# Experts: the low parts of the down matrices move from VectorE to GpSimd

## The diff under test

The low parts of the down matrices (index 2) of the 15 routed sets are made in GpSimd's program, between the fetch of rows and the store of outputs of a unit; the first two of them come one after the other in the first round. The low parts of the up matrices and of the shared expert stay on VectorE. `w_ready` becomes four counters, one for each raw buffer.

```diff
-        w_loaded, w_hi_ready, w_ready = m.sems("w_loaded", RAW), m.sem("w_hi_ready"), m.sem("w_ready")
+        w_loaded, w_hi_ready, w_ready = m.sems("w_loaded", RAW), m.sem("w_hi_ready"), m.sems("w_ready", RAW)
...
+        def wait_ready(eng, n):
+            eng.wait_ge(w_ready[n % RAW], n // RAW + 1)
+
         def load(sp, n):
             w, i = mats[n]
             if n >= RAW:
-                sp.wait_ge(w_ready, n - RAW + 1)
+                wait_ready(sp, n - RAW)
...
-        def low(dve, w, i):
+        def low(eng, w, i):
+
             n = nth[w, i]
-            dve.wait_ge(w_hi_ready, n + 1)
-            dve.tensor_tensor(w_lo[i][:, w % 2, :, :], raw[n % RAW][:, :, :], as_f32(w_hi[i][:, w % 2, :, :]),
-                              ALU.subtract).then_inc(w_ready, 1)
+            eng.wait_ge(w_hi_ready, n + 1)
+            eng.tensor_tensor(w_lo[i][:, w % 2, :, :], raw[n % RAW][:, :, :], as_f32(w_hi[i][:, w % 2, :, :]),
+                              ALU.subtract).then_inc(w_ready[n % RAW], 1)
...
             for u in range(SHARED, UNITS):
                 if u + XS < UNITS:
                     load_rows(u + XS)
+                if u == SHARED:
+                    low(pool, 1, 2)
+                if u - 2 < SETS:
+                    low(pool, u - 2, 2)
                 store_rows(u)
...
-            pool.wait_ge(w_ready, len(mats))
+            for n in range(len(mats) - RAW, len(mats)):
+                wait_ready(pool, n)
...
-                if 1 <= u - 2 < SETS:
-                    low(dve, u - 2, 2)
...
-                    pe.wait_ge(w_ready, nth[w, i] + 1)
+                    wait_ready(pe, nth[w, i])
...
-                pe.wait_ge(w_ready, nth[w, 2] + 1)
+                wait_ready(pe, nth[w, 2])
```

## What the kernel has to compute

```python
scores = softmax(xt @ gate_w.T)
top_vals, top_idx = lax.top_k(scores, 2)
combine = sum(one_hot(top_idx, 8) * top_vals[..., None], axis=1)
for each expert e:
    h = silu(xt @ W1[e] + B1[e]) * (xt @ W3[e] + B3[e])
    y += combine[:, e, None] * (h @ W2[e] + B2[e])
z = silu(xt @ sw1 + sb1) * (xt @ sw3 + sb3) @ sw2 + sb2
return y + z
```

## The kernel as it stood

| | |
|---|---|
| time, median of 3 runs | 1842.01 us (1841.67 to 1845.07) |
| profiled execution | 1842.62 us, span 1840.9 us |
| granted TensorE clock, mean | 0.936 |
| TensorE (PE) busy | 1630.5 us, 89% |
| VectorE (DVE) busy | 953.4 us, 52% |
| ScalarE (ACT) busy | 655.3 us, 36% |
| GpSimd (POOL) busy | 259.2 us, 14% |

### One profiled run, no edit

One profiled execution on the slowest core, in us unless ns is written; L12 is line 12 of the kernel. 1 busy time (PEld: TensorE's weight loads), 2 busy tenths in 40 slices (PEclk: granted clock), 3 DMA queues, 4 the chain that ended last, 5 costly groups with the idle time before them and its releaser, 6 DMA issues. The chain is left out here.

```text
span 1840.9 us, 31104 instructions
## 1 busy us (share of the span) xinstructions
PE 1630.5 (89%) x13037; PEld 1251.2 (68%) x13037; DVE 953.4 (52%) x1635; ACT 655.3 (36%) x970; POOL 259.2 (14%) x174
## 2 busy tenths in 40 slices
PE   6997868999747999999999999999977999995877
PEld 3455645666546887878787888878765777772555
DVE  3235555766443555556554646465446835524555
ACT  2223333665322343525253334434244222221232
POOL 0003113000130000000000000000002433323741
PEclk9998978999868999999999999999987999996788
DMA  9952064878342120303021221213003221215400
GB/s 347 374 172 92 13 248 172 312 284 290 113 156 72 37 73 19 91 1 91 19 73 37 55 55 44 66 28 86 2 2 126 81 95 67 70 36 167 146 14 24
DMA packets 91356, 195.49 MB, mean 106 GB/s; under 512 B 11201, under 2 KB 46657, under 8 KB 82898
## 3 DMA queue, kind: packets, MB, share of 16 engines
q1 hardware_dynamic: 87538, 181.45, 30.3%
q0 software_dynamic: 3680, 12.06, 2.0%
HBM read 182.47 MB, written 11.01 MB: 105 GB/s over the span
## 5 line engine op out<-in xcount | busy, mean ns | idle before, releaser
L1745 PE MATMUL cross_ps_r<-cross_T_hi,kv_wk_hi 128*128 128x400 f32 (+1 forms) x512 | 185.3, 362 | 16.3 <-ACT cross_keys L1556 10.6
L1639 DVE CUSTOM_DVE_ANT_0 cross_pr<-cross_ps_s,cross_mask 128x400 f32<-128x400 f32 (+2 forms) x256 | 134.6, 570 | 91.8 <-PE cross_ps_s L1765 91.4
L1745 PE MATMUL cross_ps_r<-cross_T_lo,kv_wk_hi 128*128 128x400 f32 (+1 forms) x512 | 178.0, 348 | 0.0
L1745 PE MATMUL cross_ps_r<-cross_T_hi,kv_wk_lo 128*128 128x400 f32 (+1 forms) x512 | 177.6, 347 | 0.0
L1754 PE MATMUL cross_ps_r<-kv_wv_hi,cross_T_hi 128*128 128x512 f32 (+1 forms) x416 | 170.0, 409 | 0.0
L1754 PE MATMUL cross_ps_r<-kv_wv_lo,cross_T_hi 128*128 128x512 f32 (+1 forms) x416 | 163.9, 394 | 0.0
L1556 ACT ACTIVATE cross_keys<-cross_ps_r,cross_bk 128x400 f32<-128x400 f32 (+1 forms) x128 | 76.1, 596 | 246.4 <-PE cross_ps_r L1745 246.4
L1754 PE MATMUL cross_ps_r<-kv_wv_hi,cross_T_lo 128*128 128x512 f32 (+1 forms) x416 | 163.7, 393 | 0.0
L1575 ACT ACTIVATE cross_pT<-cross_ps_r 128x512 f32<-128x512 f32 (+1 forms) x192 | 92.3, 514 | 159.3 <-PE cross_ps_r L1777 158.6
L1629 DVE TENSOR_TENSOR cross_vals<-cross_ps_r,cross_bv 128x512 f32<-128x512 f32 (+1 forms) x104 | 71.6, 689 | 144.1 <-PE cross_ps_r L1754 141.5
L1777 PE MATMUL cross_ps_r<-all_ident,cross_pr 128*128 128x128 f32 (+1 forms) x832 | 120.3, 283 | 14.7 <-DVE cross_pr L1655 9.2
(11 more groups left out here) (326 smaller groups left out, 3164.8 us busy)
## 6 DMA issues: line engine op xcount, KB each, us to landing
moe_raw<-in_w SPq DMA_DIRECT2D x48, 1024.0 KB, 6.3
ctx_raw_T<-in_ctxT SPq DMA_DIRECT2D x24, 1024.0 KB, 14.1
kv_raw_T<-in_ctxT SPq DMA_DIRECT2D x48, 400.0 KB
ctx_rows_first<-in_ctxN SPq DMA_DIRECT2D x8, 1024.0 KB, 9.7
att_raw_v<-in_a_wv SPq DMA_DIRECT2D x8, 1024.0 KB, 5.9
att_raw_o<-in_a_wo SPq DMA_DIRECT2D x16, 512.0 KB, 4.5
kv_raw_T<-in_ctxT SPq DMA_DIRECT2D x16, 402.0 KB
cross_mask<-in_mask SPq DMA_DIRECT2D x16, 400.2 KB, 4.9
```

Of the source, the lines that this page charges most:

```text
L1639: dve.tensor_tensor_reduce(pr[:, h, cols], ps_s[:, h, 0:CHV[c]], neg[:, cols], 1.0, LOW, ALU.add, ALU.max, cmax[:, h, c:c + 1]).then_inc(m ...
L1745: mm = pe.matmul(ps_r[:, at, 0:CHW[c]], w, t, start=(k == 0 and n == 0), stop=(k == KT - 1 and n == 2))
```

## Timing with the edit

The kernel now needs 0.61% more time.

The changed kernel took 1854.93 us (median of 6 runs, 1848.54 to 1861.41), the kernel before beside it 1843.76 us (6 runs, 1841.67 to 1847.15). The ratio is 1.0061, with a 95% interval of 1.0033 to 1.0088: slower by 0.6%, some 11 us.

What follows compares the result with a forecast made beforehand. From unit 7 on, TensorE's work plus a short wait for rows, fetched after an earlier unit's store, was taken as the bound. Gain and loss nearly cancel at 0 to +2 us: 1842.01 + 1 = 1843 us, range 1835 to 1853 us.

Steps and rivals of the forecast that it cites:

- the way: Down matrix's weight buffer is released about 2.5 us later; its next matrix bunches with the following one, still in time for ScalarE.
- VectorE's time: VectorE is no limit in routed units: 15 low parts, 34 us, come off it, none on the path of the end.
- GpSimd has the room: GpSimd's low part, 4.77 us, starts behind the fetch and ends before the next store, so its own transfers are not delayed.
- about 12 us: Time from the end of GpSimd's low part, near 404.4 us, to the next store.
- the forecast end at 404.4 us: End of GpSimd's low part that starts at about 399.6 us, behind the fetch issued at 398.58 us.
- I take the two as nearly even: 0 to +2 us.: Less traffic during a fetch of rows against a later tail of the weights: net 0 to +2 us.
- a gain: Less traffic while a fetch is in flight; at strongest, waits fall from 10.4 to about 6 us, time near 1837 us.
- a loss: A later tail of the weights, as the delayed matrix bunches with one nearer the next fetch of rows; no separate size.
- upper case: Every other fetch of rows costs a 3.28 us wait: waits of 24 us, 14 us more, 1856 us.

## Afterwards

### Why the prediction was wrong

The prediction was 1843 us, 1835 to 1853 us; the time was 1854.93 us, 0.61% above the kernel before (interval 0.33 to 0.88%), outside the range and slower where no change was forecast.

- **The cause.** The raw buffer of a down matrix is free only when its low part is there. GpSimd needs 4.6 us for it, where VectorE needed 2.3 us. The load that this sets free goes out 2.2 us later and stands 2.2 us ahead of the next load instead of 4 us. The two pile up in the transfer engines and are still being moved when GpSimd's store and fetch of rows come. In the microsecond behind the slow fetch at 361.55 us the weights moved 0.38 MB and GpSimd's queue 0.04 MB; behind the same fetch in the kernel before (359.90 us) it was 0.05 and 0.17 MB. The fetch so begins a microsecond late, and its last packets run into the weight load that goes out 1.02 us behind it. It took 6.6 instead of 3.2 us, and TensorE stood. Its waits for rows rose from 10.4 to 17.9 us, almost all of it at the first five fetches that follow a store (4.6 to 12.0 us); from the sixth on the load behind comes 1.75 us or more after the fetch, and the waits are the same in sum (5.8 and 5.9 us). With VectorE making all low parts and only the release held back, so that the same load went out 2.4 us later, the kernel was 0.98% slower (0.60 to 1.36%): the late release alone gives the loss.
- **Right: the way.** The prediction said that the release of a buffer would move by about 2.5 us (the load moved by 2.2 us), that its load would bunch with the next one near a fetch of rows, and that it would still come in time for ScalarE. All three happened. The price of the bunching is what it had wrong.
- **Right: VectorE's time was worth nothing.** The low parts taken off VectorE were off the path that sets the end; VectorE's busy time fell from 953.4 to 925.7 us and nothing was gained.
- **Right: GpSimd has the room.** It took 4.62 us per low part (4.77 us was assumed) and still stood 5 us or more before all but two of the stores that follow. (The prediction's "about 12 us" to the next store is too long: in the kernel before that store goes out at 409.26 us, 10.7 us behind the fetch and 4.9 us behind the forecast end at 404.4 us.) Its store and fetch were not issued later for that; the fetch only landed later. The new loads still arrived in time: ScalarE's high parts waited 0.0 us.
- **Wrong, and the step that failed: "I take the two as nearly even: 0 to +2 us."** The prediction set a gain (less weight traffic while a fetch is in flight) against a loss (bunched loads nearer to the next fetch, a later tail of the weights), gave neither a size, and let them cancel. They don't: the waits grew by 7.5 us and TensorE's busy time by 2.6 us. The change brings no thinner traffic where it would help. The load 1.02 us behind a fetch is set free by VectorE and did not move at all; the one that moved away had gone out 3.3 us behind the fetch, when a fast fetch had landed. What moved towards it was the pile ahead. Thinner traffic would have been worth something: when the load behind the fetch was held back until the fetch had landed, two of the slow fetches fell from 5.99 to 4.43 us and from 6.61 to 3.98 us. But the held load then met other fetches, and the kernel stayed 0.60% slower (0.37 to 0.83%).
- **Missing in the sum: the clock.** Behind two of the three waits of more than 3 us the next unit kept TensorE busy for 12.6 us instead of 11.1 us, at a mean granted clock of 0.87 instead of 1.00, and for 12.4 us at 0.89 behind the third. TensorE was 2.6 us longer busy over the stretch; about half of that is one more slow unit of this kind, the other half lies in the first unit, behind a long wait that both kernels have. The slow unit already stood in the kernel before (11.09 us in the unit ahead of its wait of 3.28 us, 12.63 us in the one behind) and belonged into the price of each long wait. The prediction's own upper case, every other fetch slow at 3.28 us, 24 us of waits and 1856 us, was near the measured time, but the range of 1835 to 1853 us leaves it out. As a picture it held for the first five fetches alone, and the waits were 17.9 us, not 24 us.
- **Not foreseen: the clash.** A low part of VectorE that begins while GpSimd still subtracts took 2.60 to 2.91 instead of 2.29 us, five times in the changed kernel. With GpSimd work that nothing waited for, a clash that lengthened two low parts by 0.4 us cost 0.13% (-0.06 to 0.31%); one that lengthened eight, by up to 1.0 us, cost 0.61% (0.39 to 0.82%), again with a load that came closer to a fetch. It is not needed for the loss, which came without it when only the release was late; its share in the change was not measured at its full size.
- **The counters** that replace the one count cost nothing that shows: 1.0009 (0.9987 to 1.0032) by themselves.

What stays open: whether the late release and the short clash simply add. The kernel with the late release alone was slower by 0.98%, the change by 0.61%, and the intervals overlap. Open, too, is why fetches with nearly the same loads around them differ: in the kernel before, one with loads 7.83 and 3.25 us ahead and 1.94 us behind took 5.77 us, one with loads 7.79 and 3.28 us ahead and 2.01 us behind 3.50 us. And in the kernel with the late release alone a fetch with loads 5.05 and 3.27 us ahead and the next one 1.97 us behind took 5.36 us.

### What to carry to other kernels

Work that is moved to an idle but slower engine changes more than that engine's load: ask which buffer it frees, which transfer that starts, and whether a transfer on the critical path is issued within a few microseconds behind it. Compare the distance between the issues of bulk loads and of the small latency-bound fetch before and after; here, with a third load 1 us behind the fetch, about 4 us between two 1 MB loads ahead of it was enough in four cases of five, and 2.2 us was not. Look at the first load behind the fetch as well: where it came 1.75 us or more later, the close pair cost about 1 us at most in the changed kernel. Price a wait of TensorE with the slower clock behind it.

### What the runs showed of the hardware

- Ahead of the slow fetch of 361.55 us the weight queue moved 0.38 to 0.43 MB in a microsecond, about 400 GB/s, and while it had a backlog the other queue at first got next to nothing: 0.04 MB in the microsecond behind that fetch, none for two microseconds behind that of 439.23 us in the kernel that holds back the load behind a fetch. With the weight queue all but empty, GpSimd's queue moved 0.17 MB in the same microsecond, so it had work. The Trainium skill, "DMA: Bandwidth & Descriptors", section "Queues, rings and completion order", says that each transfer engine takes turns between the queues that have work, a packet at a time, and that it drains a whole packet, typically 9 to 17 descriptors, before it switches. These traces do not show where such a packet ends, so they neither bear this out nor speak against it; what they show is that the turns were far from even in megabytes (0.38 against 0.04) over the first microsecond.
- VectorE and GpSimd were seen in each other's way where both read on-chip memory. VectorE's low part made little headway until GpSimd's ended: start 355.24 us, GpSimd's end 355.79 us, VectorE's end 357.95 us, which is 2.16 us after GpSimd's, where a whole low part takes 2.29 us. With a longer clash, GpSimd's end at 353.85 us and a low part of 3.27 us from 352.72 us on, it was 2.14 us. An instruction of VectorE with one input in PSUM took its usual 0.69 us at 354.63 us, within GpSimd's low part, and GpSimd's fills with zeros did not lengthen any of the 48 low parts (at most 2.325 us). The Trainium skill, "SBUF — State Buffer", section "Who interferes with whom", says that a VectorE instruction with two inputs in that memory contends with a GpSimd instruction that reads it, not with one that only writes it; the traces agree.
- The way from a load's issue to a fetch's length is steep. With loads issued 7.91 and 3.98 us ahead of it and one 1.04 us behind, a fetch was used 3.22 us after its issue; with loads 5.73 and 3.57 us ahead and one 1.02 us behind, 6.61 us. A shift of 2.2 us of one load and 0.4 us of the other doubled it. The load behind counts as well: with loads 5.77 and 3.26 us ahead and the next one 1.79 us behind, a fetch took 3.62 us.
